# One fused AdaLN block: VectorE's side work laid out anew, beta and biases added by transfers, the first h read from PSUM, weights loaded in halves

### What is the reference?

```python
# x: 2048 x 1024 on each core; c: 1 x 1024
mod = (silu(c) @ wmod)                       # six rows of 1024: sa, ca, ga, sb, cb, gb
ga, gb = sign * maximum(abs(.), 0.25)
h = layernorm(x) * (1 + ca) + sa
Q, K, V = h @ wq + bq, h @ wk + bk, h @ wv + bv
# reshaped, not transposed: a head is 128 rows of h, seen as 2048 rows of 64
ctx = softmax(Q @ K.T / 8) @ V               # 16 heads
a = layernorm(ctx @ wo + bo + h) * gamma + beta
x = x + ga * a                               # stored as xnew
h2 = layernorm(x) * (1 + cb) + sb
gate = softmax(h2 @ gate_w + gate_b); drop what is under 0.1, renormalise
x = x + gb * sum_e gate[:, e] * (h2 @ expert_w[e] + expert_b[e])     # 8 experts
```

### What does the change do?

- VectorE's row sums, moments, centring and scaling are now placed one by one. `side_steps` gives each a step number, from an estimate of when each step runs and when evictions are due.
- The second layernorm of tiles 0 to 3 is moved to heads 12 and 13, for which these tiles of xnew are read back into xin. h2 gets a second buffer.
- beta times ga is added to xr by an accumulating transfer, where GpSimd had added it.
- The output bias is spread once (units R) and then added to hb, for tiles 1 to 15, by accumulating transfers; the bias matmul is gone from all O units but those of tile 0.
- For the first two tiles (1 + ca) and sa are applied straight from PSUM on tiles already normalised; ScalarE makes CAb and SAb afterwards and evicts the first T unit.
- wk is loaded in halves. The first scores come after two K units and two Q units. Filler matmuls are fewer. V of head 0 is computed before Q's second half.
- M 3, 4 and 5 move to heads 4, 6 and 10, and the gate's work on VectorE is cut in three.

```diff
     if h == 0:
-        u += [("V", 0, 1), ("V", 0, 2), ("Q", 0, 2), ("Q", 0, 3), ("V", 0, 3)]
+        u += [("V", 0, 1), ("V", 0, 2), ("V", 0, 3), ("Q", 0, 2), ("Q", 0, 3)]
...
-         + [("K", 0, j) for j in range(4)] + [("Q", 0, 0), ("Q", 0, 1), ("V", 0, 0)])
+         + [("K", 0, 0), ("K", 0, 1), ("Q", 0, 0), ("Q", 0, 1), ("K", 0, 2), ("K", 0, 3), ("V", 0, 0)])
+RINGED = 10
...
+def side_lists():
+    side = {h: [] for h in range(NT)}
+    side[1] = [("stat", 4), ("stat", 5), ("centre", 4), ("scale", 4), ("clamp", 0), ("spread", 0),
+               ("centre", 5), ("scale", 5), ("clamp", 1), ("spread", 1), ("sum", 24), ("sum", 25)]
...
+    for h in range(4, NT):
+        t = h - 2
+        g = h // 2 + 2
+        work = [("pre_stat", t), ("pre_centre", t), ("pre_scale", t)]
...
+        more = {4: (33, 34, 35, 36), 5: (37, 38, 39), 6: (40, 41), 7: (42, 43), 8: (44, 45), 9: (46, 47)}
+        if h in (12, 13):
+            a = 2 * (h - 12)
+            work = [("new_stat", a), ("pre_stat", t), ("new_centre", a), ("new_scale", a),
+                    ("pre_centre", t), ("pre_scale", t), ("new_stat", t), ("new_stat", a + 1),
+                    ("new_centre", t), ("new_scale", t), ("new_centre", a + 1), ("new_scale", a + 1)]
+        if g <= LAST and h % 2 == 1:
+            work += [(w, i) for i in (2 * g, 2 * g + 1) for w in ("centre", "scale")]
+        if t >= DEFERRED and h not in (12, 13):
+            work += [("new_stat", t), ("new_centre", t), ("new_scale", t)]
+        work += [("sum", k) for k in more.get(h, ())]
+        if g <= LAST and h % 2 == 0:
+            work += [("stat", 2 * g), ("stat", 2 * g + 1)]
...
+def side_steps():
...
+            cost = COST.get(p[0], 1.35)
+            if n < soon or free + cost > CLOCK[nxt] + SLACK:
+                break
+            at[p] = n
+            free += cost
...
     def x_and_beta(q, t):
-        if t < NT - 1:
-            q.wait_ge(sem["exp_done"], STEPS * (t + 1) + 28)
+        if t == 0:
+            q.wait_ge(sem["gamga_done"], 1)
         q.wait_ge(sem["xr_in%d" % (t % 2)], 16 * (t // 2 + 1))
-        q.tensor_tensor(xr[t % 2][:, :], xr[t % 2][:, :], BETGA[:, :], ALU.add
-                        ).then_inc(sem["xrb_done"])
+        q.dma_start(xr[t % 2][:, :], BETGA[:, :], accum_op=ALU.add
+                    ).then_inc(sem["xrb_in%d" % (t % 2)], 16)
+
+    def bias_row(q, t):
...
+        if t >= 2:
+            q.wait_ge(sem["exp_done"], STEPS * (t + 1))
+        q.dma_start(hb[t % 6][:, :], bob[:, :], accum_op=ALU.add
+                    ).then_inc(sem["hbo_in%d" % (t % 2)], 16)
...
-        load_w(q, 1, wk_h)
+        load_half(q, 1, wk_h, 0, "wk_half")
         load_half(q, 0, wq_h, 0, "wq_half")
+        load_half(q, 1, wk_h, 1, "w_in1")
         load_half(q, 2, wv_h, 0, "wv_half")
         load_half(q, 2, wv_h, 1, "w_in2")
         load_half(q, 0, wq_h, 1, "w_in0")
...
             for fc in range(NFC):
-                q.matmul(out, cols(ctx[g % 2], fc, 128),
-                         W[3][:, DM * fc + 512 * j:DM * fc + 512 * (j + 1)],
-                         start=(fc == 0), stop=False)
+                mm = q.matmul(out, cols(ctx[g % 2], fc, 128),
+                              W[3][:, DM * fc + 512 * j:DM * fc + 512 * (j + 1)],
+                              start=(fc == 0), stop=(fc == NFC - 1 and g > 0))
...
-            q.matmul(out, sel[:, :], cols(borow, j, 512), start=False, stop=True
+            if g == 0:
+                q.matmul(out, sel[:, :], cols(borow, j, 512), start=False, stop=True
...
         awake(q, 20)
         for _ in units(q, FIRST[2:4]):
             pass
-        awake(q, 8)
         for _ in units(q, FIRST[4:6]):
             pass
-        awake(q, 20)
-        for _ in units(q, FIRST[6:-1]):
+        awake(q, 12)
+        for _ in units(q, FIRST[6:RINGED]):
             pass
         for n in range(3):
             scores(q, n)
-        awake(q, 16)
-        for _ in units(q, FIRST[-1:]):
+        for _ in units(q, FIRST[RINGED:]):
             pass
...
+    def mod_by_x(q, j):
...
+        for i in range(2):
+            last = q.scalar_tensor_tensor(cols(xin[i], j, 512), bank(("M", 0, j)), 1.0,
+                                          cols(xin[i], j, 512), ALU.add, ALU.mult)
+        last.then_inc(sem["unit_free"])
```

More of the change, by code:

```diff
@@ L116, with step_times @@
 QUOTA, ENDS = pace()
-SUMS = ([(0, s) for s in (13, 15, 17, 27, 29, 31)] + [(1, s) for s in (4, 6, 26, 28, 30)]
-        + [(2, s) for s in (2, 7, 9, 11, 13, 18, 20, 22, 26, 28)] + [(3, s) for s in (7, 9, 13)]
-        + [(4, 17), (4, 24)] + [(h, 24) for h in range(5, 11)])
+UNIT_US = {"T": 0.44, "C": 0.44, "Q": 1.74, "K": 1.74, "V": 1.73, "O": 1.73, "B": 1.73, "M": 1.05,
+           "R": 0.22, "E": 1.73, "G": 2.5}
+def step_times():
+    blocks = [1.15] * BLOCKS * NT
+    for k in range(len(FIRST), len(ORDER)):
+        u = ORDER[k]
+        first = ENDS[k - 1] + 1 if k > len(FIRST) else 0
+        for m in range(first, ENDS[k] + 1):
+            blocks[m] += UNIT_US[u[0]] / (ENDS[k] + 1 - first)
+    clock = [0.0]
+    for n in range(NSTEP + 8):
+        clock.append(clock[-1] + max(1.95, blocks[min(n // 2, BLOCKS * NT - 1)]) / 2)
+    return clock
@@ new lines @@
+CLOCK = step_times()
+DEFERRED = 4
+TURNS = list(range(DEFERRED, 10)) + [0, 10, 1, 2, 11, 3] + list(range(12, NT))
+def side_lists():
+    side = {h: [] for h in range(NT)}
+    side[1] = [("stat", 4), ("stat", 5), ("centre", 4), ("scale", 4), ("clamp", 0), ("spread", 0),
+               ("centre", 5), ("scale", 5), ("clamp", 1), ("spread", 1), ("sum", 24), ("sum", 25)]
+    side[2] = [("pre_stat", 0), ("sum", 26), ("pre_centre", 0), ("pre_scale", 0), ("sum", 27),
+               ("sum", 28), ("stat", 6), ("stat", 7), ("sum", 29)]
+    side[3] = [("pre_stat", 1), ("sum", 30), ("pre_centre", 1), ("pre_scale", 1), ("centre", 6),
+               ("scale", 6), ("centre", 7), ("scale", 7), ("sum", 31), ("sum", 32)]
+    for h in range(4, NT):
+        t = h - 2
+        g = h // 2 + 2
+        work = [("pre_stat", t), ("pre_centre", t), ("pre_scale", t)]
+        if h == 14:
+            work = [("pre_stat", t), ("gate_max", 0), ("pre_centre", t), ("pre_scale", t),
+                    ("gate_sum", 0), ("gate_keep", 0), ("gate_part", 0)]
+        more = {4: (33, 34, 35, 36), 5: (37, 38, 39), 6: (40, 41), 7: (42, 43), 8: (44, 45), 9: (46, 47)}
[11 more added lines that the diff above has]
+            work += [("stat", 2 * g), ("stat", 2 * g + 1)]
+        side[h] = work
+    return side
@@ new lines @@
+SIDE = side_lists()
+COST = {"stat": 1.6, "pre_stat": 1.6, "new_stat": 1.6, "clamp": 2.2, "spread": 1.5,
+        "gate_max": 0.8, "gate_sum": 1.2, "gate_keep": 1.3, "gate_part": 1.3}
+EVICT = {"Q": 0.8, "K": 0.8, "C": 0.8, "T": 0.8, "M": 0.8, "R": 0.8, "B": 0.8, "V": 0.8, "O": 0.8,
+         "E": 0.9, "G": 0.5}
+LAG = {"centre": ("stat", 6), "pre_scale": ("pre_stat", 6), "new_scale": ("new_stat", 6),
+       "gate_sum": ("gate_max", 4)}
+SLACK = 0.3
+AFTER = {}
+VALUES = [u for u in ORDER if u[0] in "KV" and u[1] in (1, 2) or u in (("K", 3, 0), ("K", 3, 1))]
@@ new lines @@
+HEAD0 = {("stat", 2): 1, ("stat", 3): 1, ("centre", 2): 5, ("scale", 2): 5, ("centre", 3): 9,
+         ("scale", 3): 9, ("sum", 16): 13, ("sum", 17): 15, ("sum", 18): 17, ("sum", 19): 21,
+         ("sum", 20): 23, ("sum", 21): 27, ("sum", 22): 29, ("sum", 23): 31}
+def side_steps():
+    due = [0.0] * (NSTEP + 1)
+    for k in range(len(FIRST), len(ORDER)):
+        u = ORDER[k]
+        if u not in VALUES:
+            due[2 * ENDS[k] + 2] += 2.2 if u[:2] == ("M", 5) else EVICT[u[0]] + (1.0 if u[0] == "Q" and u[2] % 2 == 1 else 0.0)
+    for n in range(8, NSTEP, 8):
+        due[n] += 0.8
+    at, free = dict(HEAD0), 0.0
+    left = [(h, p) for h in range(NT) for p in SIDE[h]]
+    for n in range(NSTEP):
+        free = max(free, CLOCK[n]) + due[n]
+        nxt = next((m for m in range(n + 1, NSTEP) if due[m] > 0.0), NSTEP)
+        while left:
+            h, p = left[0]
+            soon = STEPS * h + (2 if p[0] == "pre_stat" else 0)
+            soon = max(soon, AFTER.get(p, 0))
+            if p[0] in LAG:
+                what, lag = LAG[p[0]]
+                soon = max(soon, at[what, p[1] | 1 if what == "stat" else p[1]] + lag)
+            if p[0] in ("clamp", "spread"):
+                soon = max(soon, 2 * ENDS[UNIT["M", 2, 1]] + 3)
+            if p[0] == "gate_max":
+                soon = max(soon, 2 * ENDS[UNIT["G", 0, 0]] + 3)
+            cost = COST.get(p[0], 1.35)
[3 more added lines that the diff above has]
+            free += cost
+            left.pop(0)
+    assert not left, left
+    for b in range(3, 6):
+        assert at["sum", 8 * b + 7] < 2 * ENDS[UNIT["M", b, 0]], (b, at["sum", 8 * b + 7])
+    assert at["sum", 40] > 2 * ENDS[UNIT["M", 3, 1]] + 2
+    assert at["new_centre", DEFERRED] > 2 * ENDS[UNIT["M", 4, 1]] + 2
+    assert at["sum", 47] < STEPS * 10
+    return at
@@ L124 @@
+AT = side_steps()
```

(197 more changed lines are left out.)

210 lines of the change are left out of this document (118 added, 92 removed).

### What does the profiler show before the change?

The page is one execution under the profiler, slowest core; times in us unless marked ns, Lnnn a source line. Parts: engine busy times, 40 slices in busy tenths (PEclk is TensorE's granted clock), DMA queues, the critical chain, the costliest instruction groups (busy, mean ns, idle before and its releaser), DMA issues.

```text
span 1081.4 us, 22515 instructions; the slowest of 8 cores (1074.6 to 1081.4 us)
## 1 busy us (share of the span) xinstructions
PE 1021.1 (94%) x9060; PEld 514.6 (48%) x9060; DVE 651.7 (60%) x829; ACT 519.0 (48%) x625; POOL 99.6 (9%) x137
## 2 busy tenths in 40 slices
PE   0889998899999999999998999999999999999998
PEld 0355645445555465555554444444444444444443
DVE  4645677656666667656446458435653334847976
ACT  1037977889999999999997960000000000000000
POOL 1200112100011110000111121011010100000000
PEclk9899999999999999999999999999999999999999
DMA  8996945453242522413366546554032222010033
GB/s 240 215 188 214 176 119 157 128 108 83 87 108 80 119 68 63 113 36 64 61 124 106 100 92 108 165 78 78 1 42 38 36 43 77 2 65 15 1 156 155
DMA packets 83192, 105.63 MB, mean 98 GB/s; under 512 B 51953, under 2 KB 56049, under 8 KB 83090
## 3 DMA queue, kind: packets, MB, share of 16 engines
q0 software_dynamic: 22272, 42.03, 21.6%
q1 hardware_dynamic: 57698, 62.15, 20.2%
q10 hardware_dynamic: 3120, 0.01, 0.2%
HBM read 101.90 MB, written 16.78 MB: 110 GB/s over the span
## 4 chain that ended last, share of the span: by engine, by line
PE 82%; DMA 7%; DVE 3%; DVEq 3%; issue 2%; ACT 1%; POOL 1%; ACTq 0%; SPq 0%; POOLq 0%
PE P L730 39%; PE P L668 12%; PE P L649 10%; PE P L575 9%; DMA wq_sb<-wq 4%; PE P L607 4%; PE P L586 4%; DMA mod<-wmod 2%; PE P L618 2%; ACT PT L505 1%; DVEq L912 1%; DVEq L895 1%; DVE mod L796 1%; PE P L611 1%; PE P L543 0%
## 5 line engine op out<-in xcount | busy, mean ns | idle before, releaser
L505 ACT ACTIVATE PT<-P 128x1024 bf16<-128x1024 f32 x512 | 492.1, 1024 | 100.2 <-PE P L651 88.7
L1095 DVE SCALAR_TENSOR_TENSOR facc<-P,wgate,facc 128x1024 bf16<-128x1024 f32 x88 | 112.9, 1283 | 139.0 <-PE P L730 137.6
L668 PEld LDWEIGHTS P<-Vt,PT 128*128 128x128 bf16 x4096 | 139.8, 98 | 118.2 <-issue 117.9
L668 PE MATMUL P<-Vt,PT 128*128 128x65 bf16 x4096 | 170.3, 194 | 9.2 <-DVE ct L896 8.6
L730 PE MATMUL P<-wv_sb,h2T 128*128 128x512 bf16 x512 | 112.1, 379 | 0.0
L730 PE MATMUL P<-wk_sb,h2T 128*128 128x512 bf16 x512 | 111.3, 379 | 0.0
L730 PE MATMUL P<-wo_sb,h2T 128*128 128x512 bf16 x512 | 110.8, 379 | 0.0
L730 PE MATMUL P<-wq_sb,h2T 128*128 128x512 bf16 x432 | 94.2, 379 | 0.0
L649 PE MATMUL P<-Qn,Kt 64*128 64x512 bf16 x256 | 82.4, 383 | 3.5 <-DVE Qx L867 1.9
L649 PE MATMUL P<-Qx,Kt 64*128 64x512 bf16 x256 | 82.2, 381 | 0.7 <-ACT PT L505 0.6
L651 PE MATMUL P<-Qx,Kt 64*128 64x512 bf16 x256 | 82.5, 383 | 0.0
(11 more groups left out here) (145 smaller groups left out, 918.8 us busy)
## 6 DMA issues: line engine op xcount, KB each, us to landing
mod<-wmod POOLq DMA_DIRECT2D x32, 512.0 KB, 4.8
xin<-x SPq DMA_DIRECT2D x16, 512.0 KB, 5.4
mod<-wmod SPq DMA_DIRECT2D x16, 512.0 KB, 9.9
xr<-x SPq DMA_DIRECT2D x16, 512.0 KB, 4.1
xnew<-xr SPq DMA_DIRECT2D x16, 512.0 KB, 2.6
wq_sb<-ew POOLq DMA_DIRECT2D x16, 256.0 KB, 6.1
wk_sb<-ew POOLq DMA_DIRECT2D x16, 256.0 KB, 5.9
wv_sb<-ew POOLq DMA_DIRECT2D x16, 256.0 KB, 6.7
```

The costliest lines, as they stand in the source:

```text
L505: q.activation(PT[n % 4][:, :], S[n % 3][:, :], AF.Exp, bias=-3.0, scale=0.125).then_inc(sem["exp_done"])
L668: mm = q.matmul(pv3[:, b, :], cols(PT[n % 4], 4 * i + b, 128), v4[:, h % 4, 2 * p + i, :], start=(p == 0 and i == 0 and b == 0), stop=(p = ...
L1095: q.scalar_tensor_tensor(acc, ps[:, :], w, acc, ALU.mult, ALU.add).then_inc(sem["job_free"])
```

### How fast was the old version?

| | before |
|---|---|
| device time, median of 3 runs | 1085.68 us (1085.65 to 1086.0) |
| the profiled execution, its slowest core's span | 1081.4 us |
| spans of the 8 cores | 1074.6 to 1081.4 us |
| TensorE busy | 1021.1 us (94%) |
| VectorE busy | 651.7 us (60%) |
| ScalarE busy | 519.0 us (48%) |
| GpSimd busy | 99.6 us (9%) |
| first and last exponential | 65.2 and 638.1 us |

### What did the forecast say?

TensorE was taken to set the pace in the first 640 us, with about 20 us idle in early heads and at the gate. The sum was 1085.7 - 6 - 9 - 1.5 = 1069 us, range 1058 to 1080 us.

### Did it help?

Change in run time: +2.2%.

The changed kernel takes 1109.4 us (median), against 1085.8 us before in the same series: ratio 1.0221, 95% interval 1.0187 to 1.0254. It is slower by 2.2%, where 1069 us had been forecast.

What follows compares the result with a forecast made beforehand.

Steps and rivals of the forecast that it cites:

- second term of the sum: TensorE's waits in the first 640 us: placing VectorE's work between evictions should return about 9 us of about 20 idle.
- The strongest way to the other side: Late beta and bias transfers delay evictions a microsecond in 14 heads, plus slow clock restart: 1092 us; chance of slower 0.11.
- The first term, the bias: Attention's O units: 28 fewer bias matmuls at 0.21 us each save 6 us, nearly all in full stretches.
- The third term, the start: Kernel start: one V unit done ahead of the wait for wq's second half gives about 1.5 us.

### Why was the prediction wrong?

**Main cause.** The forecast was 1069 us; 1109.4 us was measured, 2.2% above the kernel before. The largest part of the loss is the order of SyncE's program. The side work of an odd head now ends with the scaling of h2, and SyncE's queue holds, behind its wait for that, the transposition of h2 (the trip), a 512 KB reload of xr and only then the two transposes of hb, the first layernorm's tiles, into hT, which the next head's first Q unit reads. TensorE, which had never waited for hT, waited 13.1 to 21.6 us on every core, and heads 8, 10 and 12 took 27.3 us longer. With nothing changed but the transposes put ahead, the kernel took 1.0026 times the time before (1.0001 to 1.0051) instead of 1.0221, and these heads 32.7, 36.1 and 32.9 us instead of 41.8, 43.4 and 40.5. With only the reload put behind the transposes, head 8 fell to 32.7 us too (head 10 to 36.5, head 12 only to 39.0), so in heads 8 and 10 it is the load just ahead that costs, and not the late start.

**The step that failed** is the second term of the sum: placing VectorE's work between evictions "should return about 9 us", with the new waits named only as a remote way to the other side. Half of it was right and even too low: heads 1 to 3 gained 12.1 us. What it put at nothing, without a reason, is what VectorE's new order does to the queue that waits for it. Heads 8, 10 and 12 lost 27.3 us by it and by the traffic together, and the transposes put ahead took 24.0 us of that back. Everything was there to be read in the two kernels: h2's scaling placed last, hb's first, SyncE's program still with h2 ahead of hb.

**The strongest way to the other side** was 1092 us, by late landings of the added transfers for beta and bias, at which VectorE would stop, and a slow clock. It named a real second cost and missed the first. With these transfers left out the kernel took 1.0075 times the time before, and the median of its eight cores' spans fell from 1102.1 to 1086.3 us (1080.5 before the change); with them sent ten steps later it took 1.0205 times, and that median was 1093.4 us. But TensorE's wait for hT was still 10.4 to 18.0 us without them, and heads 8, 10 and 12 lost only 5.6 of their 27.3 us. Their cost lies mostly elsewhere, and some of it seems to stay when SyncE's order is good: heads 2, 4 and 14 take 36.3, 38.5 and 38.3 us with the transposes first, and 35.8, 35.4 and 36.0 us without the added transfers and in the old order. That makes an estimate of 5.9 us. A kernel with the transposes first and without the added transfers was not run, so this is not shown.

**The first term, the bias**: 28 matmuls fewer, 6 us. Put back into the kernel with the transposes first, in one run, they cost 0.39 us a head over heads 5 to 13, where 0.43 was forecast. The size was right. But the steady heads from 7 on do not show the gain: with the transposes first, heads 7, 11 and 13 are 0.1, 0.3 and 0.6 us longer than before. What took it back there is not shown. Heads 6 and 10 are 2.0 and 3.3 us longer in it: they took over the spread of a row of mod from heads 3 and 14, four matmuls of 0.63 us each. Head 4, which took over one from head 2, is 2.4 us longer with the added transfers and 0.7 us shorter without them.

**The third term, the start**: 1.5 us were to be gained by a V unit ahead of the wait for wq. The first exponential came about 5 us earlier, but head 0 took 51.3 us instead of 43.7, a net loss of about 2.5 us. TensorE waited 2.0 to 6.0 us for the halves of wv, without fillers. On the core that waited longest the clock fell in that time. Its windows from 72 us on:

```profile
72.00:78.00 6.00, 2.50 (x14) 0.98 (x11) 2.23 (x6) 1.50 (x4) 0.00 (x0) 0.67 1.17 168
78.00:84.00 6.00, 6.00 (x53) 2.47 (x51) 1.60 (x3) 2.69 (x3) 0.00 (x0) 0.76 0.95 239
```

Before, core 6 had a granted clock of 1.00 in these two windows, but 0.73 from 66 to 72 us, so a dip as such is not new. Q's third unit, which waits for the second half of wq, was evicted from 89.4 us on instead of 85.8, though that half had landed at 82.0 us (83.7 before): three V units, the first of them at the lower clock, stood ahead of it. Fillers and the order of the first units were changed together, and their shares were not parted.

**Why heads lose more than the wait.** Head 8 of the slowest core waited 7.3 us and lost about 9. The granted clock was 0.78 and 0.80 in the 16 us from 370 us on, that is, it fell from 2.4 to 1.2 GHz for part of them, while TensorE had work again from 378 us. A clock of 0.80 for the 8 us after the wait costs 1.6 us by an estimate from these rows, and 7.3 and 1.6 make 8.9. The Trainium skill's page "TensorE: Matmul & The Clock Gate" (Part 1: The HAM clock gate) says that the gate follows how busy the engine has recently been. The trace agrees: TensorE had been busy for 0.69 of the 8 us from 370 us on, and before, when it was busy for all 8, the clock was 1.00.

**What stays open.** With the transposes first, the median of a run's cores was 1080.4 us, as before (1080.5), and the slowest core took about 5 us more, where it had been 3. Single cores meet waits of TensorE of up to 12.2 us behind transfers that land late, in head 14 behind a transposition of h2, and in head 2. The late pair for head 2 can be put down to the added transfers: the later transpose of that pair landed 11.3 to 20.7 us after its issue in the changed kernel, up to 23.4 us in the variants that keep them, 7.4 to 11.1 us without them, and 2.7 to 2.8 us before. Why some cores lose by it and others do not was not settled.

### What carries over to other kernels?

When the order of one engine's work changes, go through every queue that waits for it in program order, and ask for each entry what now stands behind a later event than before. The entry with the nearest deadline goes first, and no large load right ahead of it: here two lines moved were worth about 2% of the time. Look also at the median core of a run: sending the added transfers ten steps later gained 8.7 us there and nothing on the slowest core. Side work taken from crowded stages costs again in stages where TensorE has no idle time, so count it in both.

### What did the runs show of the hardware?

- A transpose of a 128 x 1024 bf16 tile by transfer lands in 2.7 us with a free queue. The pair of head 8, right behind a 512 KB load on the same queue, had landed after 6.5 to 12.3 us on the eight cores (5.9 and 10.3 us for its two on the slowest), and with that load moved behind after 2.8 to 4.3 us. The Trainium skill's page "DMA: Bandwidth & Descriptors" (Queues, rings and completion order) says that on each transfer engine a ring's descriptors are consumed in order. These landings agree.
- Even the issue is slowed: a pair of transposes held SyncE for 2.6 us in a free queue and for 3.9 to 4.7 us behind the load.
- Transfers on the other queue slow them too. The pair sent near 143 us has no load ahead of it on SyncE's queue; the median core had its later one after 2.8 us before, 7.9 us without the added transfers and 17.6 us with them. In the 16 us from 364 us on, the software queue, which is GpSimd's, took 8.0% of the transfer engines before and 41.8% changed:

```profile
q1 hardware_dynamic: 3456, 1.84, 57.3%
q0 software_dynamic: 144, 0.52, 8.0%
```

```profile
q1 hardware_dynamic: 3516, 2.08, 65.2%
q0 software_dynamic: 470, 1.47, 41.8%
```

- An addition to xr that took GpSimd 2.2 us took an accumulating transfer 6.6 us in the median to land, and 4.4 to 15.7 us by what else was under way; it costs GpSimd 0.9 us to issue.
